# A denominator sum over four steps instead of two, and the register product in two jobs

### Which function is being tuned?

```python
xn = layernorm(x)                              # x is [8, 1024, 256], float32
# A: 8 heads; q and k of 128 + 32 dims each, low rank from 32 latent dims
scores = einsum('bhsd,bhtd->bhst', q, k) * (128 + 32) ** -0.5
o = einsum('bhst,bhtd->bhsd', softmax(scores), v_c)
a = o.transpose(0, 2, 1, 3).reshape(b, s, 8 * 128) @ W_O + b_O
# B: 16 heads of 16 dims; every token is marked pos or not (cosine with a guide, over 0.9)
logits = einsum('bqhd,bkhd->bhqk', q * 16 ** -0.5, k)
x_pos = masked softmax @ v, keys: 5 registers + marked tokens
x_neg = masked softmax @ v, keys: 5 registers + unmarked tokens
# a token takes x_pos or x_neg by its own mark; the 5 register queries take their mean
out = concat([(x_pos[:, :5] + x_neg[:, :5]) / 2, chosen])
return x + a + out @ W_proj + b_proj
```

### What does the change do?

Pool adds the exponentials of four steps, in three adds into the buffer of the first, before one ones product: A has 8 such products a batch instead of 16, and 24 adds instead of 16. The four buffers are given out in a rotated order, so that the sum's buffer is the last of its four to be overwritten, and ACT's waits follow. The product comes at every fourth step; A's denominators are copied from PSUM two steps later than before, in B too (step 3 for step 1), and M[2] joins B's jobs at step 4 instead of 3. Pool's scalings and splits are placed anew between the adds. `rv` becomes two jobs of 128 small matmuls, at steps 12 and 13, with VectorE's six operations on its result done once for each. In the first batch the q and k projections are spread wider.

```diff
@@ -38,7 +38,8 @@
 PRIMED = 1
-PAIRS = STEPS_A // 2
+QUADS = STEPS_A // 4
+ADDS = 3 * QUADS
 PACK = QB_ // 2
@@ -100,7 +101,8 @@
     s[10][2] += [("rt", 0), ("rt", 1)]
-    s[13][2] += [("rv", 0)]
+    s[12][2] += [("rv", 0)]
+    s[13][2] += [("rv", 1)]
     for c, at in enumerate((45, 47, 53, 55)):
@@ -123,10 +125,10 @@
     if first:
-        for at, name in ((2, "qk0"), (5, "qk1"), (10, "qk2"), (13, "qk3")):
+        for at, name in ((2, "qk0"), (7, "qk1"), (14, "qk2"), (20, "qk3")):
             s[at][1].append((name, 0))
             s[at + 1][1].append((name, 1))
-    for c, at in enumerate((3, 4, 6, 8, 18, 20, 22, 26)):
+    for c, at in enumerate((4, 5, 6, 10, 18, 19, 22, 26) if first else (3, 4, 6, 8, 18, 20, 22, 26)):
         s[at][1].append(("vb", c))
@@ -163,7 +165,7 @@
-THREE = 3
+THREE = 4
 TAIL = [("po", c) for c in range(4, NC)]
@@ -360,8 +362,10 @@
+
         if kind == "a":
-            return (PT if k % 4 < 2 else PTx)[:, k % 2]
+            at = (k + k // 4) % 4
+            return (PT if at < 2 else PTx)[:, at % 2]
         return PT[:, k % 2]
@@ -646,18 +650,15 @@
                     load_b(0, 0)
-                elif g == 1:
                     store_fill(0, None, "qk1")
                     load_b(0, 1)
-                    store_fill(0, None, "qk2")
-                    load_b(0, 2)
                 if g:
                     recs(b, "b", GB - 1)
-                if not before and g == 1:
-                    store_fill(0, None, "qk3")
-                    load_b(0, 3)
+                if not before and g in (1, 2):
+                    store_fill(0, None, f"qk{g + 1}")
+                    load_b(0, g + 1)
@@ -771,16 +772,20 @@
         def clear_z(b):
-            wait_apart(pool, dn_done, b * PAIRS + PAIRS)
+            wait_apart(pool, dn_done, b * QUADS + QUADS)
             nc.gpsimd.memset(Z[:, 0:2 * QB_ * 144].bitcast(F32), 0.0).then_inc(z_clear, 1)
-        def add_pair(n, i):
-
-            k = 2 * i + 1
-            wait_apart(pool, pv_done, n * STEPS + k)
-            wait_apart(pool, e_done, n * (2 * STEPS) + (2 * k + 2))
-            to = probs("a", k - 1)
-            nc.gpsimd.tensor_tensor(to, to, probs("a", k), ALU.add).then_inc(summed, 1)
+        def add(n, i):
+
+            for j in range(1, 4):
+                k = 4 * i + j
+                if j == 1:
+                    wait_apart(pool, pv_done, n * STEPS + k)
+                else:
+                    wait_apart(pool, summed, n * ADDS + (3 * i + j - 1))
+                wait_apart(pool, e_done, n * (2 * STEPS) + (2 * k + 2))
+                to = probs("a", 4 * i)
+                nc.gpsimd.tensor_tensor(to, to, probs("a", k), ALU.add).then_inc(summed, 1)
@@ -820,18 +825,16 @@
         def a_steps(n, b, before):
-            for i in range(PAIRS):
-                g, at = i // 4, i % 4
-                add_pair(n, i)
-                if at == 0:
-                    if g >= 2:
-                        scale(n, "a", g - 2)
-                    elif before:
-                        scale(b, "b", GB - 2 + g)
-                if before and i == 1:
+            for i in range(QUADS):
+                add(n, i)
+                if before and i == 0:
                     residual(b, 1)
-                if not before and i in (1, 3, 5, 7):
-                    do_split(0, None, f"qk{i // 2}")
+                if before and i < 2:
+                    scale(b, "b", GB - 2 + i)
+                if i in (4, 6):
+                    scale(n, "a", i // 2 - 2)
+                if not before and i in (0, 1, 3, 5):
+                    do_split(0, None, f"qk{(0, 1, 3, 5).index(i)}")
@@ -936,13 +939,16 @@
             if kind == "a" and of_a >= 4:
-
-                act.wait_ge(pv_done, step - 3)
-                act.wait_ge(summed, n * PAIRS + (of_a - 4) // 2 + 1)
-                if of_a % 2 == 0:
-                    act.wait_ge(dn_done, n * PAIRS + ((of_a - 4) // 2 + 1))
+                i = of_a // 4
+                if of_a % 4 == 3:
+
+                    act.wait_ge(dn_done, n * QUADS + i)
+                else:
+                    act.wait_ge(pv_done, step - 2)
+                    act.wait_ge(summed, n * ADDS + (3 * (i - 1) + of_a % 4 + 1))
             elif kind == "b" and of_a < 2:
-                act.wait_ge(dn_done, n * PAIRS + (PAIRS - 1))
+                act.wait_ge(pv_done, n * STEPS + (k - 1))
+                act.wait_ge(summed, n * ADDS + (ADDS - 2 + of_a))
             elif kind == "b" or (later and of_a < 2):
@@ -969,7 +975,7 @@
-            act.wait_ge(dn_done, n * PAIRS + 4 * (g + 1))
+            act.wait_ge(dn_done, n * QUADS + 2 * (g + 1))
             if not (n == 0 and g < 2):
@@ -995,7 +1001,7 @@
                     take_out(n, "a", k // NC - 1)
-                if k > NC and k % NC == 1:
+                if k > NC and k % NC == 3:
                     take_dens(n, k // NC - 1)
@@ -1007,7 +1013,7 @@
                     take_out(b, "b", k // NC - 1)
-                if k == 1:
+                if k == 3:
                     take_dens(b, GA - 1)
@@ -1149,7 +1155,7 @@
                     pe.wait_ge(m_free[rt.bank], rt.upto())
-                for q in range(QB_):
+                for q in range(2 * j[1], 2 * j[1] + 2):
                     for c in range(NC):
@@ -1204,16 +1210,16 @@
-            g, c = i // 4, i % 4
+            g, c = i // 2, i % 2
             if c == 0:
                     pe.wait_ge(dn_free, n * GA + g)
-            pe.wait_ge(summed, n * PAIRS + (i + 1))
+            pe.wait_ge(summed, n * ADDS + 3 * (i + 1))
             for jj in range(4):
-                last = mm(DN[32 * jj:32 * jj + 32, :], ones32[:, :], probs("a", 2 * i)[:, jj, :],
-                          start=(c == 0), stop=(c == 3), skip_group_check=True)
+                last = mm(DN[32 * jj:32 * jj + 32, :], ones32[:, :], probs("a", 4 * i)[:, jj, :],
+                          start=(c == 0), stop=(c == 1), skip_group_check=True)
             last.then_inc(dn_done, 1)
@@ -1264,8 +1270,8 @@
                     values(b, STEPS_B - 1, "b")
-                if k >= 3 and k % 2 == 1:
-                    denominators(n, b, (k - 3) // 2)
+                if k >= 6 and k % 4 == 2:
+                    denominators(n, b, (k - 6) // 4)
                 some(k, 2)
@@ -1285,8 +1291,8 @@
                     values(b, STEPS_A - 1, "a")
-                if k == 1:
-                    denominators(b, b, PAIRS - 1)
+                if k == 2:
+                    denominators(b, b, QUADS - 1)
                 some(k, 2)
@@ -1479,18 +1485,19 @@
             elif kind == "rv":
-                mv4 = m[:, 0:32].rearrange("p (q w r) -> p q w r", q=PACK, w=2)
+                i = j[1]
+                mv3 = m[:, 16 * i:16 * i + 16].rearrange("p (w r) -> p w r", w=2)
                 for w in range(2):
-                    own.link(v.stream_shuffle(rt1[:, :, w, :], mv4[:, :, w, :], [(1 - w) * DB + a % DB for a in range(32)]))
+                    own.link(v.stream_shuffle(rt1[:, i, w, :], mv3[:, w, :], [(1 - w) * DB + a % DB for a in range(32)]))
                 own.settle()
-                own.link(v.reciprocal(rt1[:, :, :, :], rt1[:, :, :, :]))
+                own.link(v.reciprocal(rt1[:, i], rt1[:, i]))
                 own.settle()
-                    own.link(v.scalar_tensor_tensor(rt2[:, w], mv4[:, :, w, :], halves[:, w:w + 1], rt1[:, :, w, :],
+                    own.link(v.scalar_tensor_tensor(rt2[:, w, i, :], mv3[:, w, :], halves[:, w:w + 1], rt1[:, i, w, :],
                                                     ALU.mult, ALU.mult))
                 own.settle()
-                v.tensor_tensor(ORn[:, :, :], rt2[:, 0], rt2[:, 1], ALU.add).then_inc(free, 1)
+                v.tensor_tensor(ORn[:, i, :], rt2[:, 0, i, :], rt2[:, 1, i, :], ALU.add).then_inc(free, 1)
             elif kind == "po":
@@ -1504,8 +1511,9 @@
-            rv = b_spot(b, b == B - 1, ("rv", 0))
-            wait_apart(dve, m_free[rv.bank], rv.upto())
+            for i in range(PACK):
+                rv = b_spot(b, b == B - 1, ("rv", i))
+                wait_apart(dve, m_free[rv.bank], rv.upto())
             wait_apart(dve, o_done, b * GROUPS + (GA + QB_))
@@ -1570,7 +1578,7 @@
-        n0, per = own.n, GROUPS + 1 + 1 + 5
+        n0, per = own.n, GROUPS + 1 + 1 + 2 * 5
         for b in range(B - 1):
```

### What did one profiled run look like?

The page is one execution under the profiler, slowest core; times in us unless marked ns, Lnnn a source line. Parts: engine busy times, 40 slices in busy tenths (PEclk is TensorE's granted clock), DMA queues, the critical chain, the costliest instruction groups (busy, mean ns, idle before and its releaser), DMA issues.

```text
span 3126.6 us, 46317 instructions
## 1 busy us (share of the span) xinstructions
PE 2953.8 (94%) x17410; PEld 1298.3 (42%) x17410; DVE 2249.3 (72%) x4021; ACT 1680.2 (54%) x1947; POOL 1137.1 (36%) x616
## 2 busy tenths in 40 slices
PE   5879999999999999999999999999999999999997
PEld 4634433443344443444334433444434443344433
DVE  5765777767777687767777677766777677776792
ACT  2424555545655556545565456545565455654575
POOL 6646322452225512254224522255122542235201
PEclk9979999999999999999999999999999999999999
DMA  4516125300352024511254003430244102540001
GB/s 146 177 29 117 34 67 115 82 16 30 104 98 62 20 64 103 106 27 32 68 113 84 16 30 104 97 63 20 60 103 107 31 30 57 114 96 16 17 17 36
DMA packets 128489, 211.48 MB, mean 68 GB/s; under 512 B 47561, under 2 KB 76137, under 8 KB 128121
## 3 DMA queue, kind: packets, MB, share of 16 engines
q1 hardware_dynamic: 124160, 201.10, 27.2%
q10 hardware_dynamic: 4104, 7.42, 0.6%
HBM read 136.21 MB, written 71.97 MB: 67 GB/s over the span
## 4 chain that ended last, share of the span: by engine, by line
PE 77%; DVE 12%; DMA 3%; POOL 3%; issue 3%; ACT 1%; ACTq 0%; POOLq 0%; SPq 0%; DVEq 0%
PE O L1201 22%; PE M L1102 13%; PE M L1096 10%; DVE mx L1442 10%; PE S L1186 8%; PE S L1189 6%; PE M L1122 4%; PE M L1215 4%; PE M L1166 2%; PE M L1168 2%; PE M L1134 2%; POOL PTx L733 1%; DMA recb_d<-RC 1%; PE M L1111 1%; PE M L1140 1%
## 5 line engine op out<-in xcount | busy, mean ns | idle before, releaser
L1442 DVE TENSOR_REDUCE mx<-M 128x1 f32<-128x512 f32 x3072 | 1973.0, 684 | 620.8 <-PE M L1102 329.2
L950 ACT ACTIVATE PT<-S 128x1024 f32<-128x1024 f32 x1280 | 1241.9, 1022 | 780.8 <-PE S L1189 497.1
L1102 PE MATMUL M<-KB,QB 50*128 50x512 f32 x2048 | 668.8, 482 | 44.8 <-ACT stg L987 11.6
L1102 PEld LDWEIGHTS M<-KB,QB 50*128 50x128 f32 x2048 | 277.5, 186 | 690.4 <-DVE mx L1442 413.1
L1201 PE MATMUL O<-PT,VB 128*32 128x512 f32 x4096 | 559.4, 618 | 0.7 <-ACT PT L950 0.7
L1096 PE MATMUL M<-KA,QA 98*128 98x512 f32 x1024 | 433.6, 470 | 29.7 <-DVE mx L1442 22.0
L783 POOL TENSOR_TENSOR PT<-PT 128x2048 f32<-128x2048 f32 x64 | 292.0, 4563 | 326.2 <-PE O L1201 233.0
L1189 PE MATMUL S<-QB,KB 52*128 52x512 f32 x2048 | 381.3, 437 | 2.9 <-ACT PT L950 2.6
L950 ACT ACTIVATE PTx<-S 128x1024 f32<-128x1024 f32 x256 | 249.9, 1022 | 244.1 <-PE S L1186 243.6
L783 POOL TENSOR_TENSOR PTx<-PTx 128x2048 f32<-128x2048 f32 x64 | 292.2, 4565 | 211.2 <-PE O L1201 138.6
L1096 PEld LDWEIGHTS M<-KA,QA 98*128 98x128 f32 x1024 | 175.6, 191 | 351.2 <-issue 179.1
(11 more groups left out here) (151 smaller groups left out, 1920.3 us busy)
## 6 DMA issues: line engine op xcount, KB each, us to landing
qk_d<-stg SPq DMA_DIRECT2D x32, 1024.0 KB
KA<-kt_d SPq DMA_DIRECT2D x48, 512.0 KB, 7.4
QB<-qk_d SPq DMA_DIRECT2D x192, 128.0 KB
KB<-qk_d SPq DMA_DIRECT2D x192, 128.0 KB
kt_d<-stg SPq DMA_DIRECT2D x16, 1024.0 KB
RB<-recb_d SPq DMA_DIRECT2D x64, 256.0 KB
PT<-in_x SPq DMA_DIRECT2D x8, 1024.0 KB, 5.6
RB<-rec_d SPq DMA_DIRECT2D x32, 256.0 KB
```

Of the source, the lines that this page charges most:

```text
L950: nc.scalar.activation(probs(kind, of_a)[:, 2 * pair:2 * pair + 2, :], Sg[pair][:, :].rearrange("p (j s) -> p j s", j=2), ACT.Exp, scale=S ...
L1102: done = mm(m[:, :], QB[rows, 2 * q + a, at:at + P], KB[rows, 2 * q + a, keys], start=True, stop=True)
L1442: v.tensor_reduce(mx[:, g % 2, unit, kh:kh + 1], m[:, :], AX.X, ALU.max).then_inc(free, 1)
```

### How long did it take before?

| | before |
| --- | --- |
| measured time | 3130.5 us (3128.25 to 3132.53) |
| profiled execution, time / span | 3128.41 us / 3126.6 us |
| TensorE matmul busy | 2953.8 us (94%) |
| VectorE busy | 2249.3 us (72%) |
| ACT busy | 1680.2 us (54%) |
| Pool busy | 1137.1 us (36%) |
| mean granted TensorE clock | 0.974 |
| chain of waits, by engine | PE 77%, DVE 12%, DMA 3%, POOL 3%, issue 3% |
| chain of waits, line L1215 (denominators) | 4% |
| Pool's adds, L783 | 128 of about 4.56 us |

### What was predicted before the run?

The prediction took A to be bound by TensorE, busy for 144.5 of 148 us. Its terms, -64 + 10 - 32 + 20 + 8, came to about -58 us, giving 3072 us, with a range of 3035 to 3115 us.

### Did it help?

The kernel now needs 1.6% less time.

The changed kernel takes 3077.88 us (median of 4 runs, 3072.27 to 3093.61) against 3131.39 us before in the same measurement: the ratio is 0.9841, with a 95% interval of 0.9815 to 0.9867. It was forecast at 3072 us, in 3035 to 3115. The profiled execution took 3083.09 us, its span is 3081.3 us.

What follows compares the result with a forecast made beforehand.

Steps and rivals of the forecast that it cites:

- 64 us for 64 products: In A: eight of a batch's 16 denominator products go, 1.04 us of TensorE each, saving about 8 us a batch, 64 in all.
- 10 us for buffers that come free late: In A: buffers come free only shortly before ACT wants them; 10 us taken off the gain for late ones.
- Pool's eight more adds a batch fit: In A: eight more adds of 4.57 us a batch bring Pool to some 118 us in a stage of about 140.
- 32 us for `rv` in two jobs: In B: two halves should mostly avoid the 2.36 us gap and the low clock after it, 4 us a batch, 32 saved.
- 20 us lost to Z's late loads: In B: Z's loads, issued behind the later denominator copy, arrive after `rs` is due, costing 2 to 3 us a batch, 20 in all.
- 8 us for VectorE's second round and the third tile's later start: In B: VectorE's second round for `rv` and the third tile's later start cost about 1 us a batch, 8 in all.
- The slower case: Pool paces A, the clock still falls after `rv`, `rs` waits 3 us a batch: about 3155 us; slower by over 0.2%: 0.08.

### Why was the prediction right?

The main cause is settled: **A is bound by TensorE, and the change takes eight of the 16 denominator products of every batch off it.** A fell from 136.4 to 129.9 us in a middle batch, and TensorE's busy time in it from 133.6 to 127.1 us. Over eight batches A lost 53.9 us, the other stages grew by 8.6, and the profiled span fell by 45.3. With the change left in place and only the remaining products issued twice, the seven batches behind the first took 954.5 us in A, against 954.2 before and 909.2 changed. That kernel took 3136.6 us, against 3127.7 before in the same measurement; the changed kernel took 3077.9, against 3131.4 in its own.

- **64 us for 64 products, less 10 us for buffers that come free late.** The sum, 54 us, is what A lost, but both terms were off, and that they add up is luck. The seven batches behind the first lost 45.0 us for 56 products, 0.80 us each. A product lasts 1.04 us in its row, yet the job behind it starts only 0.85 us later than it would without one, and with the products issued twice one more cost 0.86 us: a duration is not a cost where an instruction starts before the one ahead of it has ended. Late buffers cost nothing: TensorE is idle for 2.8 us of a middle batch's A before and after. The other 8.9 us are the first batch's (154.0 to 145.1). There the change also spread the projections, and 4.5 us less stood at the lower clock. With the products issued twice this batch's A took 144.2 us, with still less time at the lower clock, so how much of its gain the products made is not shown.
- **Pool's eight more adds a batch fit.** Its load in A rose from 77.9 to 111.4 us of 130. ACT waited for an add once in the middle batch's A, for 2.5 us, and TensorE's idle time did not grow. Pool did not slow VectorE's row maxima either: they take 683 ns each against 684 before. The Trainium skill, SBUF — State Buffer, section "Who interferes with whom", says that a VectorE instruction with at most one SBUF input, outside the modes that use two ports, does not contend with GpSimd. The reductions here read PSUM, and the trace agrees with it, with those 683 and 684 ns.
- **32 us for `rv` in two jobs: the term that was too large.** `rv` is the register queries' product with the values. In one burst of 256 small matmuls TensorE is idle for about 2.1 us in every batch (16.8 us in eight); in halves it is so twice only, 2.6 us in all. The stretch from the register scores to the end of B became 11.6 us shorter, but that holds 9.4 us less time at the lower clock (64.9 to 55.5). Between two kernels with 64.9 us each, which differ in this split alone, it was 11.8 us; whole kernels with `rv` put back in one job were, by medians, 15.8 and 21.9 us slower. The other part of the 32 us was the low clock behind the burst. There it did go: in `rv` or right behind it the clock fell in all eight batches before, for 44 us in all, and in two after, for 17 us. But it fell elsewhere in B instead: B stood at 1.2 GHz for 71.7 us in the profile before and for 71.7 us in the profile after.
- **20 us lost to Z's late loads.** Right in the mechanism: the loads of Z, the tile that the register scores read, stand behind the copy of A's denominators, which now comes two steps later, and TensorE waited 14.8 us for them in eight batches, 1.9 us each against the 2 to 3 forecast. B up to its register scores grew by 22.2 us; the rest goes with the 0.6 us a batch of the next point and with 9.4 us more at the lower clock. With Z's loads put ahead of that copy the wait was gone, this stretch was 13.1 us shorter and the kernel took 3067.1 us.
- **8 us for VectorE's second round and the third tile's later start.** With Z's loads put first and the wait gone, the steps up to the register scores still took 22.8 us where they took 22.2: 0.6 us a batch, about 5 us in all. That is not VectorE's second round, for with `rv` put back in one job as well they took the same 22.8. VectorE was busy for 7.4 us more in the whole run. What the third tile's later start alone cost was not tried.
- **The slower case** that was feared had Pool pacing A. It did not come: A's length follows TensorE's busy time to 0.1 us.

So the forecast of 58 us, against 53.5 measured by the medians and 45.3 between the two profiled executions, was right in what bounds A and in the wait for Z. That it came so close is in part luck: the products brought less than the 64 us, late buffers and the first batch's A made up for it, and `rv` brought about a third of its 32 us between the two profiles.

What stays open: what TensorE waits for in the gap within `rv` (the profile has it as "issue"), and what decides in which batch the clock falls. In each of the eight bursts of the kernel before, a transfer of instructions (0.02 MB) starts 0.2 to 0.4 us ahead of the gap, and the gap ends 1.2 to 1.4 us behind the end of that transfer. This fits a shortage of instructions. But such transfers also stand in halves that ran without a gap, and no run tried it. The Trainium skill, Runtime: NRT & Kernel Launch, section "Instruction fetch mechanics", says that instructions are streamed to an engine in blocks of 256 and that the cost of crossing from one to the next is mostly hidden. No run here shows what the gap is; if it is this, 2.1 us of it are not hidden in a burst of so many short matmuls.

### What carries over to other kernels?

Where one engine is busy for 98% of a stage, its work may be traded for over five times as much time on an engine with 40% of the stage to spare (here 6.5 us of TensorE a batch for 36.6 us of Pool, eight adds of 4.57); check the spare engine by the idle time of the busy one, not by its own load. Take a job's cost from the starts of its neighbours, with and without it, not from its duration. When a step that frees something moves later, look at what stands behind it on the same queue: here loads that did not depend on it came late, and moving them ahead was worth about 11 us more by the medians, with intervals that overlap.

### What did the runs show of the hardware?

- A burst of 256 matmuls of 8 columns each stops once for about 2.1 us, in each of eight batches; two bursts of 128, a step apart, stopped only twice in a whole run (2.6 us in all, and 0.6 and 4.0 us in the two experiments that kept the halves).
- In such a burst or within 2 us behind it the clock fell to 1.2 GHz in all 24 batches of the three kernels that have it whole, and in six of 24 of the three that have it in halves (one profiled execution each).
- The spread of the runs goes with the clock: the changed kernel's four runs took 3072.3, 3072.7, 3083.1 and 3093.6 us at mean granted clocks of 0.980, 0.980, 0.976 and 0.972.
- Taking away the wait in front of one fall of the clock did not reduce the low time: with Z first it was 88.8 us of B, with the wait 71.7, in one profiled execution each.
